# x and context of later batches turned by DMA; the bias of Q and K and the split of V moved

### Which function is being tuned?

```python
# cut to what matters; 16 heads of 16, rotary Q and K, softmax over 128 keys
x = x + tanh(g_xattn) * attention(layernorm(x), ctx, ctx, Wq, bq, Wk, bk, Wv, bv, Wo, bo)
# the (64, 128, 256) rows are taken as sequences; each expert takes its top 16 tokens of a sequence
logits = silu(h @ router_w1) @ router_w2                 # h = layernorm(x)
probs = softmax(logits.transpose(0, 2, 1))               # over the tokens, per expert
weights, idx = top_k(probs, 16)                          # then divided by their sum
out_e = (silu(h[idx] @ w1[e]) * (h[idx] @ w2[e])) @ w3[e]
x = x + tanh(g_ffn) * scatter_add(idx, out_e * weights)
```

### What was edited?

In the woven part x (normalised) and context of batch 28 and later are cast in SBUF (ScalarE, two casts behind the last exponentials of step 6 of iteration n-4), split there (VectorE, two subtractions ahead of the gate of step 7), and turned into xT by a DMA transpose at the end of the same iteration; TensorE's four transposes of these batches go. XS lies in a weight buffer that is free by then. In steps 4 the bias of Q and K is the first thing that VectorE does. In the first phase V is projected in the next iteration's first part, its low part is made at that iteration's start, and the stores of the first two split weights with the loads behind them stand in iterations 2, 4, 6 and 8 instead of all in iteration 2.

```diff
+        XS = raw[1][...].bitcast(F16).rearrange("p (b a k q) -> p b a k q", b=2, a=2, k=2 * K)
+        X_FROM = START + E // 2 + 4
+        def x_by_dma(n):
+            return n >= X_FROM
 ...
@@ SyncE
             def load_ctx(n):
-                    need(sp, s_xT_ps, n - 1)
+                    if x_by_dma(n - 2):
+                        sp.wait_ge(s_xs_lo, n - 1 - X_FROM)
+                    else:
+                        need(sp, s_xT_ps, n - 1)
+            def turn_inputs(n):
+                if has(n) and x_by_dma(n):
+                    sp.wait_ge(s_xs_lo, n - X_FROM + 1)
+                    sp.wait_ge(s_v_done_ps, n - 1)
+                    need(sp, s_xT_in, 16 * (n - X_FROM))
+                    sp.dma_start_transpose(xT[:, n % 2, :, :, :].rearrange("p a k q -> p (a k) q"),
+                                           XS[:, n % 2, :, :, :].rearrange("p a k q -> p (a k q)")
+                                           ).then_inc(s_xT_in, 16)
                 load_x(t + 6)
+                if t in (2, 6):
+                    keep_split(t // 4, 0)
+                if t in (4, 8):
+                    load(t // 4 - 1, 1)
                 turn_qk(t + 2)
-                if t == 2:
-                    for m in range(2):
-                        keep_split(m, 0)
-                        load(m, 1)
 ...
                 turn_qk(t + 2)
+                turn_inputs(t + 4)
@@ TensorE
             def turn_x(n):
-                if not has(n):
+                if not has(n) or x_by_dma(n):
                     return
             def project_qk(n):
-                pe.wait_ge(s_xT_lo, n + 1)
+                if x_by_dma(n):
+                    pe.wait_ge(s_xT_in, 16 * (n - X_FROM + 1))
+                else:
+                    pe.wait_ge(s_xT_lo, n + 1)
 ...
                 weigh_v(t - 1, 2)
+                project_v(t + 1)
                 turn_x(t + 3)
 ...
                 route_1(t - 3)
-                project_v(t + 2)
+                if t == START - 1:
+                    project_v(t + 2)
@@ ScalarE
             def x_high(n):
+                if has(n) and x_by_dma(n):
+                    if n == X_FROM:
+                        act.wait_ge(w_lo[1], E)
+                    need(act, s_xT_in, 16 * (n - 1 - X_FROM))
+                    act.wait_ge(s_xn_ready, n + 1)
+                    act.wait_ge(s_c_in_done, 16 * (n + 1))
+                    high(XS[:, n % 2, HI, 0:K, :], xn[:, :])
+                    high(XS[:, n % 2, HI, K:2 * K, :], c_in[:, n % 2, :]).then_inc(s_xs_hi, 1)
 ...
                         exps(t, 0)
-                        x_high(t + 3)
+                        if not x_by_dma(t + 3):
+                            x_high(t + 3)
 ...
                         exps(t, 3)
+                        if x_by_dma(t + 4):
+                            x_high(t + 4)
@@ VectorE
             def x_low(n):
+                if has(n) and x_by_dma(n):
+                    dve.wait_ge(s_xs_hi, n - X_FROM + 1)
+                    dve.tensor_tensor(XS[:, n % 2, LO, 0:K, :], xn[...], XS[:, n % 2, HI, 0:K, :], ALU.subtract)
+                    dve.tensor_tensor(XS[:, n % 2, LO, K:2 * K, :], c_in[:, n % 2, :][...],
+                                      XS[:, n % 2, HI, K:2 * K, :], ALU.subtract).then_inc(s_xs_lo, 1)
 ...
                 p_low(t - 1, 2)
+                v_low(t)
 ...
                 logits(t - 4)
-                v_low(t + 1)
+                if t == START - 1:
+                    v_low(t + 1)
 ...
                     g, k = routed(t)
+                    if s == 4:
+                        bias_qk(t + 3)
                     if previous(u, f)[0] >= 1:
                         weighted(previous(u, f)[0] - 1, previous(u, f)[1])
 ...
                     if s == 1:
-                        x_low(t + 3)
+                        if not x_by_dma(t + 3):
+                            x_low(t + 3)
 ...
-                    if s == 4:
-                        bias_qk(t + 3)
 ...
                         p_low(t, 2 if by_dma(t) else 1)
+                    if s == 7 and x_by_dma(t + 4):
+                        x_low(t + 4)
 ...
                     gate(u, f)
```

More of the change, by code:

```diff
@@ L171, in flamingo_kernel @@
             "p (b a h q) -> p b a h q", b=2, a=2, h=4)
+        XS = raw[1][:, :, :].rearrange("p k f -> p (k f)").bitcast(F16).rearrange(
+            "p (b a k q) -> p b a k q", b=2, a=2, k=2 * K)
         pick = sb("pick", [P, 2, TILES, QE, 2, TOP], F16)
@@ L246, in flamingo_kernel @@
         s_xT_lo = sem("xT_lo")
+        s_xs_hi = sem("xs_hi")
+        s_xs_lo = sem("xs_lo")
+        s_xT_in = sem("xT_in")
         s_qk_ps = sem("qk_ps")
@@ L748, in m_free @@
                         g, k = routed(n)
-                        if order[at] == "x" and has(n + 3):
+                        if order[at] == "x" and has(n + 3) and not x_by_dma(n + 3):
                             pe.wait_ge(s_xT_lo, n + 4)
@@ L1138, in x_high @@
             def x_high(n):
-                if has(n):
+                if has(n) and x_by_dma(n):
[6 more added lines that the diff above has]
+                    high(XS[:, n % 2, HI, K:2 * K, :], c_in[:, n % 2, :]).then_inc(s_xs_hi, 1)
+                elif has(n):
                     act.wait_ge(s_xT_ps, n + 1)
@@ L1153, in norm_x @@
                     act.wait_ge(s_x_in_done, 16 * (n + 1))
-                    need(act, s_xT_ps, n)
+                    if x_by_dma(n - 1):
+                        act.wait_ge(s_xs_lo, n - X_FROM)
+                    else:
+                        need(act, s_xT_ps, n)
                     act.activation(xn[:, :], x_in[:, n % 2, :], ACT.Identity, bias=ln_shift[:, 0:1],
@@ L1365, in x_low @@
             def x_low(n):
-                if has(n):
+                if has(n) and x_by_dma(n):
+                    dve.wait_ge(s_xs_hi, n - X_FROM + 1)
+                    dve.tensor_tensor(XS[:, n % 2, LO, 0:K, :], xn[:, :].rearrange("p (k q) -> p k q", q=P),
+                                      XS[:, n % 2, HI, 0:K, :], ALU.subtract)
+                    dve.tensor_tensor(XS[:, n % 2, LO, K:2 * K, :],
+                                      c_in[:, n % 2, :].rearrange("p (k q) -> p k q", q=P),
+                                      XS[:, n % 2, HI, K:2 * K, :], ALU.subtract).then_inc(s_xs_lo, 1)
+                elif has(n):
                     dve.wait_ge(s_xT_hi, n + 1)
```

### Where does the old version spend its time?

One profiled execution on the slowest core, in us unless ns is written; L12 is line 12 of the kernel. 1 busy time (PEld: TensorE's weight loads), 2 busy tenths in 40 slices (PEclk: granted clock), 3 DMA queues, 4 the chain that ended last, 5 costly groups with the idle time before them and its releaser, 6 DMA issues. The chain is left out here.

```text
span 2704.0 us, 61282 instructions
## 1 busy us (share of the span) xinstructions
PE 2591.5 (96%) x20784; PEld 1729.1 (64%) x20784; DVE 1886.5 (70%) x3629; ACT 1577.3 (58%) x3610; POOL 2081.3 (77%) x1994
## 2 busy tenths in 40 slices
PE   6788999999999999999999999999999999999997
PEld 5675666666666666666666666666666666666664
DVE  5787888877777777777777777777777655555443
ACT  5787676665665565565565556556556544444442
POOL 5776888877878887887888788788788776676666
PEclk9888999999999999999999999999999999999999
DMA  5766888878878878787877887888888755555554
GB/s 139 160 135 154 218 208 208 217 152 179 179 156 188 169 162 183 167 175 170 175 173 164 189 171 160 183 167 169 174 165 182 167 137 127 125 125 127 125 125 90
DMA packets 627636, 442.21 MB, mean 164 GB/s; under 512 B 461440, under 2 KB 569984, under 8 KB 627328
## 3 DMA queue, kind: packets, MB, share of 16 engines
q1 hardware_dynamic: 553600, 371.15, 53.7%
q0 software_dynamic: 73728, 67.14, 20.9%
HBM read 228.43 MB, written 100.66 MB: 122 GB/s over the span
## 5 line engine op out<-in xcount | busy, mean ns | idle before, releaser
L45 PE MATMUL bank<-X,W 128*128 128x512 f16 x6144 | 1455.1, 379 | 1.5 <-ACT X L1093 1.5
L675 POOL DMA_INDIRECT out_dram<-Y,slot_row x512 | 822.4, 1606 | 177.0 <-issue 88.8
L45 PEld LDWEIGHTS bank<-X,W 128*128 128x128 f16 x6144 | 583.2, 98 | 544.0 <-issue 1.9
L664 POOL TENSOR_TENSOR U<-sg,U 128x512 f16<-128x512 f32 x512 | 650.3, 1270 | 344.1 <-ACT U L1093 341.8
L45 PE MATMUL bank<-W,U 128*128 128x256 f16 x6144 | 754.0, 272 | 3.3 <-DVE Y L1503 1.7
L45 PEld LDWEIGHTS bank<-W,U 128*128 128x128 f16 x6144 | 589.6, 98 | 99.4 <-DVE Y L1503 2.6
L1518 DVE SCALAR_TENSOR_TENSOR sg<-sg,bank 128x512 f32<-128x512 f32 x512 | 351.3, 686 | 414.7 <-ACT sg L1216 413.1
L1093 ACT ACTIVATE U<-sg 128x512 f16<-128x512 f32 x512 | 322.7, 630 | 532.3 <-DVE sg L1525 528.7
L1216 ACT ACTIVATE sg<-bank 128x512 f32<-128x512 f32 x512 | 305.7, 597 | 321.0 <-PE bank L45 317.9
L1503 DVE TENSOR_SCALAR Y<-bank,slots 128x256 f32<-128x256 f32 x512 | 245.9, 480 | 241.6 <-PE bank L45 240.0
L1093 ACT ACTIVATE X<-bank 128x512 f16<-128x512 f32 (+1 forms) x513 | 302.7, 596 | 186.5 <-PE bank L925 177.7
(11 more groups left out here) (125 smaller groups left out, 2620.8 us busy)
## 6 DMA issues: line engine op xcount, KB each, us to landing
W<-w_split SPq DMA_DIRECT2D x336, 512.0 KB, 6.1
w_raw<-in_w_dram SPq DMA_DIRECT2D x48, 512.0 KB, 5.1
w_split<-W SPq DMA_DIRECT2D x48, 512.0 KB, 3.6
x_in<-in_x_dram SPq DMA_DIRECT2D x64, 128.0 KB, 3.3
c_in<-in_ctx_dram SPq DMA_DIRECT2D x64, 128.0 KB
x_res<-in_x_dram SPq DMA_DIRECT2D x64, 128.0 KB
out_dram<-x SPq DMA_DIRECT2D x64, 128.0 KB, 2.7
out_dram<-Y,slot_row POOLq DMA_INDIRECT x512, 3.9
```

What stands on the lines that cost most here:

```text
L45: mm = eng.matmul(out, stationary(a, k), moving(b, k), start=(first and n == 0), stop=(last and n == len(todo) - 1), skip_group_check=True)
L664: pool.tensor_tensor(U[:, u % 2, LO, f, :], sg[:, f % 2, :], U[:, u % 2, HI, f, :], ALU.subtract).then_inc(s_u_lo, 1)
L675: pool.indirect_dma_start(out=out_rows, out_offset=bass.IndirectOffsetOnAxis(ap=slot_row[:, u % 2, t:t + 1], axis=0), in_=Y[:, t, :], in_o ...
```

### How long did it take before?

| | |
|---|---|
| time, median of 3 runs | 2703.8 us (2700.0 to 2704.06) |
| the profiled execution's own time | 2705.82 us |
| its span | 2704.0 us |
| TensorE busy | 2591.5 us (96%) |
| GpSimd busy | 2081.3 us (77%) |
| VectorE busy | 1886.5 us (70%) |
| ScalarE busy | 1577.3 us (58%) |

### What did the forecast say?

From 500 us on TensorE, busy 98.4%, was taken to set the pace. Gains of 23 + 13 + 10 less 4 given back made 42 us, so 2662 us, with 2640 to 2686.

### Did it help?

Run time went down by 1.3%.

The kernel after the change takes 2666.4 us (median of 4 runs, 2664.4 to 2667.17) against 2703.37 us beside it: ratio 0.9865, 95% interval 0.9849 to 0.9881, 37.0 us less.

A forecast was written before the change was run, and what follows sets the result against it.

The forecast's parts named there:

- The bias: On VectorE, Q and K's bias put first falls into its wait for TensorE; about 23 us of TensorE idle go.
- The transposes: On TensorE, 36 batches lose four transposes, priced at 0.43 us a batch, 15 us together; 13 us counted.
- The first phase: TensorE's waits for V's split (15.1 us) and h (13.5 us): half the first, a little of the second, 10 us.
- What was given back: Casts and subtractions before the eighth gate, and one more DMA transpose a batch: 4 us lost.
- slow case: Eighth gate about 1 us later and transposes holding up weight loads stall TensorE 2 us a batch: 2730 us; slower 0.06.

### Why was the prediction nearly right in its sum, and wrong in several of its steps?

2662 us was forecast and 2666.4 measured; the forecast gain was 42 us, the measured one 37. The main cause of the gain is the place of the bias of Q and K on VectorE: with it alone put back the kernel takes 2685.7 us, so it is worth 19 of the 37 us. Turning x and context by DMA is worth 7.6 us (2674.0 with TensorE turning them), the spread stores 3.6 (2670.0 with them put back), V's move 0.3 (2666.7). Each was undone alone, on occasions on which the kernel before took 2701.0 to 2703.4 us, so each price is uncertain by 1 to 2 us. They add to 31; the other 6 us appear only in combination or lie in that spread.

**The bias: the step failed.** The forecast said that, put first, the bias falls into VectorE's wait for TensorE, as its product has ended, and that the 22.8 us of TensorE's idle time go. TensorE's wait for the bias did go, but the bias has a second condition: it overwrites the one buffer that GpSimd's sine products of the previous batch still read. Timeline of the kernel before, one batch: TensorE's value product, the router's second product, the next product, and GpSimd's sine products earlier on:

```profile
1223.65 1.96 POOL L602 TENSOR_TENSOR rot_b<-qk,rope 128x256 f32<-128x256 f32 x2
...
1227.39 1.46 PE L45 MATMUL bank<-X,W 128*128 128x512 f16 x6
1229.44 0.22 PE L45 MATMUL bank<-rw,aT 128*128 128x16 f16 x3 [0.59 <-DVE qk L1418]
1229.76 1.47 PE L45 MATMUL bank<-W,U 128*128 128x256 f16 x12
```

The same place in a batch of the kernel after in which nothing on TensorE waits:

```profile
1208.66 1.46 PE L45 MATMUL bank<-X,W 128*128 128x512 f16 x6
1209.95 0.22 PE L45 MATMUL bank<-rw,aT 128*128 128x16 f16 x3
1210.03 1.47 PE L45 MATMUL bank<-W,U 128*128 128x256 f16 x12
```

In a batch where GpSimd is later, the select product, which may start only when VectorE has scaled the expert's output Y, has to wait:

```profile
815.10 1.96 POOL L626 TENSOR_TENSOR rot_b<-qk,rope 128x256 f32<-128x256 f32 x2
...
817.16 0.69 DVE L1468 SCALAR_TENSOR_TENSOR qk<-bank,bqk 128x512 f32<-128x512 f32 x1 [4.15 <-POOL rot_b L626]
...
817.77 0.47 DVE L1553 TENSOR_SCALAR Y<-bank,slots 128x256 f32<-128x256 f32 x1
...
818.30 0.26 PE L993 MATMUL bank<-AUX,pick 128*128 128x12 bf16 x4 [1.89 <-DVE Y L1553]
818.42 1.91 PE L45 MATMUL bank<-X,W 128*128 128x512 f16 x6
...
820.25 2.65 PE L45 MATMUL bank<-W,U 128*128 128x256 f16 x12
```

The bias starts as the sine products end (815.10 + 1.96), Y behind it, and select behind Y. That chain costs 13.3 us of TensorE's listed waits, and with a second buffer for Q and K it vanishes and 18 us with it (2648.3 us). An estimated 3 us of these 18 is clock. Behind this wait and one that ended at 1443 us, though not behind two others as long, the granted clock fell to 0.50, the lower of its two levels (1.2 and 2.4 GHz): in the last two rows above six products take 1.91 us and twelve 2.65, against 1.46 and 1.47 at the higher level. In the kernels before and with two buffers it was 1.00 all through batches 24 to 63. The windows view of the kernel after (its last three columns are the clock, the DMA share and GB/s):

```profile
820.00:822.60 2.60, 2.60 (x16) 1.79 (x15) 1.40 (x3) 1.03 (x3) 2.41 (x3) 0.50 1.27 70
```

In batches 16 to 23 TensorE had waited only 0.4 us for the bias before, so there the chain was pure loss, 4.1 us. The row on the sine products (1223.65) stood in the very stretch that the forecast was read from; only TensorE's release of the bias was looked at.

The forecast's 23 us was also too small for what went, and the two errors met. Idle time is listed between the modelled end of one matmul and the start of the next. By starts, in the two batches shown first above, the product behind the value product came 2.05 us behind it before (1227.39 to 1229.44) and 1.29 after (1208.66 to 1209.95), and the one behind that 0.32 and 0.08: 1.00 us for a listed 0.59. Summed over batches 24 to 63 in the same way, 40 distances to the router's product came to 80.0 us against 40 x 1.29, and 40 behind it to 9.5 us against 40 x 0.08: 34.7 us lost before. Select's late starts, summed so, cost 11.8 us after (79 distances, 113.7 us against 79 x 1.29). With the 4.1 us of batches 16 to 23 that leaves 34.7 - 11.8 - 4.1 = 18.8 us, near the 19 measured; that the forecast's 23 us came as near is luck.

**The transposes: the price was right, the size of the gain was not.** Four transposes were priced at 0.43 us, 13 us counted in all. From the value product to the next product the trace shows 1.72 us before (1207.26 to 1208.98) and 1.29 after (1188.92 to 1190.21), so 0.43 us a batch and 15.5 in 36. TensorE's rows of the kernel before, and then of the kernel after:

```profile
1207.26 1.46 PE L45 MATMUL bank<-X,W 128*128 128x512 f16 x6
...
1208.98 1.47 PE L45 MATMUL bank<-W,U 128*128 128x256 f16 x12
```

```profile
1188.92 1.46 PE L45 MATMUL bank<-X,W 128*128 128x512 f16 x6
...
1190.21 1.47 PE L45 MATMUL bank<-W,U 128*128 128x256 f16 x12
```

The kernel gained 7.6 of that, and 11.9 once Q and K had two buffers. So with one buffer the turning by DMA gives back 8 us, with two 3.6. The chain over Y takes 3.5 us of the 8, as in batches 24 to 63 select's late starts cost 11.8 us, and 8.3 with TensorE turning x; the clock that fell behind it takes the estimated 3 us, as with TensorE turning x it held there. The 3.6 us with two buffers go, by starts, to products that wait for GpSimd's low part of U (1.9 us), to the attention's output product, which waits for the routing's exponentials (1.1), and to smaller delays.

**The first phase: right sum, wrong part.** 10 us were forecast, mostly from V's split; the first gather came 10.4 us earlier, but with V put back alone it moved by 1.1 us although the wait for V was back at 14.9 us (1.7 with the whole change). Part of what TensorE no longer waits for V it waits for the split of the probabilities (18.0 us up to 217 us, against 14.0 with V put back), and its busy time up to the first gather is longer (162.2 us against 156.5 for the same 1907 products). That the other engines, nearly as full there, set the pace (VectorE 166.5 us of 217.3, ScalarE 162.5) was not tried. The stores did more: with them put back alone the first gather came 6.0 us later, and one wait for h is 7.3 us again. Before, SyncE issued four transfers of 512 KB just ahead of h's transpose:

```profile
73.80 0.51 SPq L394 DMA_DIRECT2D w_split<-W  x1
74.36 0.43 SPq L389 DMA_DIRECT2D w_raw<-in_w_dram  x1
74.89 0.81 SPq L394 DMA_DIRECT2D w_split<-W  x1
75.75 0.49 SPq L389 DMA_DIRECT2D w_raw<-in_w_dram  x1
...
77.77 1.43 SPq L424 DMA_TRANSPOSE hT<-H  x1
```

TensorE's product that waited for it, in the timeline of the kernel before, and the one that answers to it after:

```profile
84.81 0.82 PE L45 MATMUL bank<-hT,rw 128*128 128x128 f16 x6 [7.16 <-DMA hT<-H]
```

```profile
79.30 0.82 PE L45 MATMUL bank<-hT,rw 128*128 128x128 f16 x6 [1.79 <-DMA hT<-H]
```

One wait of 7.16 us became one of 1.79. The forecast had counted "a little" for it.

**What was given back: named in the wrong place.** The forecast allowed 4 us for the new casts, subtractions and the DMA transpose ahead of the eighth gate, and its slow case was that gate. No wait of TensorE for a gate grew beyond 0.5 us. What TensorE lost again it lost ahead of the select product, through the bias, by the clock that fell behind it, and in the small waits named above.

### What carries over to other kernels?

Before an instruction is moved forward in an in-order engine's list, list all that it waits for, the readers of the buffer that it overwrites included: one that is ready later holds up everything now behind it, and a second buffer can be worth as much as the move (18 us here). On a pipelined TensorE price a stall by the distance between starts in a batch with it and one without, not by the listed idle time. A wait that vanishes in a stage where other engines are nearly as full can leave the time almost as it was (waiting for V down from 14.9 to 1.7 us, 1.1 us gained at the first gather), while taking away one long wait behind a burst of transfers gave 6.0 us there, of which 3.6 reached the end.

### What did the hardware show?

Two subtractions of x and of context have the same shape and stand one behind the other, yet take 455 and 1374 ns in the median. The kernel after, tile views, and a stretch of its timeline:

```profile
L1411 DVE TENSOR_TENSOR w_raw<-xn,w_raw x36: 412/455/1343, 597.6 to 1961.0; 128x256 f16<-128x256 f32 x36
L1413 DVE TENSOR_TENSOR w_raw<-c_in,w_raw x36: 411/1374/1380, 598.5 to 1962.2; 128x256 f16<-128x256 f32 x36
```

```profile
1183.26 0.44 DVE L1411 TENSOR_TENSOR w_raw<-xn,w_raw 128x256 f16<-128x256 f32 x1
...
1183.38 1.33 POOL L688 TENSOR_TENSOR U<-sg,U 128x512 f16<-128x512 f32 x1
...
1183.62 1.37 DVE L1413 TENSOR_TENSOR w_raw<-c_in,w_raw 128x256 f16<-128x256 f32 x1
```

The second one ends 0.28 us after GpSimd's low part of U (1184.99 against 1184.71), which reads two operands from SBUF as it does. So it goes in 28 of the 36 batches: the second subtraction takes 1371 to 1380 ns and ends 0.28 to 0.29 us behind that low part. In the seven in which it overlaps none, it takes 411 to 430 ns; the one left took 887. The Trainium skill, page SBUF — State Buffer, section "SBUF: two separate sides", says that a VectorE operation with two SBUF inputs and a GpSimd operation that reads SBUF take turns, the later one blocked until the first ends; the trace agrees here, with 0.96 us more than the shortest such subtraction (0.41 us). Before, one subtraction of the same data, x and context together, read PSUM and took 680 ns.
